# Layer norms with the means subtracted during the power, the scaling split over two engines and the second half evicted by VectorE

## The diff under test

`norm_rows` on VectorE first subtracts the means of all tiles, without waiting for `rstd`. When `rstd` is there, VectorE scales the first half of the tiles in place and ScalarE the second half, in place too. The second half of the columns is copied out of PSUM, with gain and shift, by VectorE instead of ScalarE, but in the very first norm. GpSimd adds the bias as soon as the subtractions have read `x`. Norms of one tile subtract and scale on VectorE and copy out on ScalarE. The filler matmuls ahead of the transposes become 6 instead of 10, 11 instead of 13 in the last layer's first norm, and 8 instead of 10 in its two others; the very first norm keeps its 4.

```diff
--- before.py
+++ after.py
@@ -33,7 +33,8 @@
 NG = H // GROUP
 
 
-WARM_NORM, WARM_OWN, WARM_FIRST, WARM_START, WARM_SPLIT, WARM_CROSS, WARM_MIXED = 10, 13, 4, 6, 4, 4, 4
+WARM_NORM, WARM_OWN, WARM_FIRST, WARM_START, WARM_SPLIT, WARM_CROSS, WARM_MIXED = 6, 11, 4, 6, 4, 4, 4
+WARM_LATE = 8
 WARM_QUERIES, WARM_STACKS, WARM_MAXIMA, WARM_DRAIN = 3, 5, 2, 3
 WARM_SECOND, WARM_FEED = 3, 4
 UNITS = 2
@@ -431,7 +432,8 @@
         qst_ready, zeros_ready, dve_consts = sem("qst_ready"), sem("zeros_ready"), sem("dve_consts")
         stacks_ready, masks_ready, folded = sem("stacks_ready"), sem("masks_ready"), sem("folded")
         blocks_ready = sem("blocks_ready")
-        ln_var, ln_rstd, ln_xhat, bias_added = sem("ln_var"), sem("ln_rstd"), sem("ln_xhat"), sem("bias_added")
+        ln_var, ln_rstd, ln_centred, bias_added = sem("ln_var"), sem("ln_rstd"), sem("ln_centred"), sem("bias_added")
+        ln_first, ln_last = sem("ln_first"), sem("ln_last")
         own_rows = sem("own_rows")
         max_split = Signal(sem("max_split"), lambda layer: 0 if wide(layer) else NG * UNITS)
         pv_step = Signal(sem("pv_step"), sums_of)
@@ -465,8 +467,26 @@
         def norm_wait(eng, signal, s, i):
             eng.wait_ge(signal, 3 * s + i + 1)
 
-        def tiles_before(s, i):
-            return sum(norm_tiles(layer, k) for layer in range(LAYERS) for k in range(3) if (layer, k) < (s, i))
+
+        def first_tiles(layer, i):
+            return (norm_tiles(layer, i) + 1) // 2
+
+        def last_tiles(layer, i):
+            return norm_tiles(layer, i) - first_tiles(layer, i)
+
+        def tiles_before(part, s, i):
+            return sum(part(layer, k) for layer in range(LAYERS) for k in range(3) if (layer, k) < (s, i))
+
+        def rows_scaled(eng, s, i, t):
+            n = first_tiles(s, i)
+            if t < n:
+                eng.wait_ge(ln_first, tiles_before(first_tiles, s, i) + t + 1)
+            else:
+                eng.wait_ge(ln_last, tiles_before(last_tiles, s, i) + t - n + 1)
+
+        def evicted_by_vector(s, i, half):
+
+            return half == 1 and (s, i) != (0, 0)
 
 
 
@@ -678,7 +698,7 @@
                 if (s, i) == (OWN, 0):
                     pool.wait_ge(own_rows, 1)
                 else:
-                    pool.wait_ge(ln_xhat, tiles_before(s, i) + norm_tiles(s, i))
+                    norm_wait(pool, ln_centred, s, i)
                 rows = stream(s, i)
                 pool.wait_ge(bias_in[s], 16)
                 g.tensor_tensor(rows, rows, bias[s][:, i, :].unsqueeze(1).broadcast_to([P, query_tiles(s), D]),
@@ -846,12 +866,22 @@
                 ve.tensor_scalar(var_eps[:, 0:n], mv[:, 0:n, 1], EPS, None, ALU.add).then_inc(ln_var, 1)
 
             def norm_rows(s, i):
-                norm_wait(dve, ln_rstd, s, i)
+
                 rows = stream(s, i) if i else x[:, :, :]
                 for t in range(norm_tiles(s, i)):
-                    ve.tensor_scalar(x_hat[:, t, :], rows[:, t, :], mv[:, t, 0:1], rstd[:, t:t + 1],
-                                     ALU.subtract, ALU.mult).then_inc(ln_xhat, 1)
-                mm.skip(norm_banks(s, i))
+                    last = ve.tensor_scalar(x_hat[:, t, :], rows[:, t, :], mv[:, t, 0:1], None, ALU.subtract)
+                last.then_inc(ln_centred, 1)
+                norm_wait(dve, ln_centred, s, i)
+                norm_wait(dve, ln_rstd, s, i)
+                for t in range(first_tiles(s, i)):
+                    ve.tensor_scalar(x_hat[:, t, :], x_hat[:, t, :], rstd[:, t:t + 1], None, ALU.mult).then_inc(ln_first, 1)
+                for half in range(norm_banks(s, i)):
+                    use = mm.take()
+                    if evicted_by_vector(s, i, half):
+                        use.filled(dve)
+                        ve.tensor_scalar((h_t if i else h_self)[:, 2 * P * half:2 * P * (half + 1)], use.ps[:, 0:2 * P],
+                                         vec[s][:, V_G + i:V_G + i + 1], vec[s][:, V_B + i:V_B + i + 1],
+                                         ALU.mult, ALU.add).then_inc(use.free, 1)
 
             def take_own_rows():
                 mm.skip(1)
@@ -1138,8 +1168,14 @@
                 if (s, i) in FOLD_BEFORE:
                     fold(*FOLD_BEFORE[s, i])
                 n = norm_tiles(s, i)
+                norm_wait(act, ln_centred, s, i)
+                norm_wait(act, ln_rstd, s, i)
+                for t in range(first_tiles(s, i), n):
+                    sc.activation(x_hat[:, t, :], x_hat[:, t, :], ACT.Identity, scale=rstd[:, t:t + 1]).then_inc(ln_last, 1)
                 for half in range(norm_banks(s, i)):
                     use = mm.take()
+                    if evicted_by_vector(s, i, half):
+                        continue
                     use.filled(act)
                     at = slice(2 * P * half, P * min(n, 2 * half + 2))
                     sc.activation((h_t if i else h_self)[:, at], use.ps[:, 0:at.stop - at.start], ACT.Identity,
@@ -1406,9 +1442,10 @@
                     use = mm.take()
                     use.writable(pe)
                     if half == 0:
-                        keep_warm(use.ps[:, :], {(0, 0): WARM_FIRST, (OWN, 0): WARM_OWN}.get((s, i), WARM_NORM))
+                        keep_warm(use.ps[:, :], {(0, 0): WARM_FIRST, (OWN, 0): WARM_OWN, (OWN, 1): WARM_LATE,
+                                                 (OWN, 2): WARM_LATE}.get((s, i), WARM_NORM))
                     for t in range(2 * half, min(n, 2 * half + 2)):
-                        pe.wait_ge(ln_xhat, tiles_before(s, i) + t + 1)
+                        rows_scaled(pe, s, i, t)
                         last = te.transpose(use.ps[:, P * (t % 2):P * (t % 2) + P], x_hat[:, t, :], ident)
                     last.then_inc(use.full, 1)
                     uses.append(use)
```

## The computation

```python
def layernorm(x, g, b):
    mu = jnp.mean(x, axis=-1, keepdims=True)
    var = jnp.mean((x - mu) ** 2, axis=-1, keepdims=True)
    return (x - mu) * jax.lax.rsqrt(var + EPS) * g + b

for layer in range(4):                       # head width 8, 8, 64, 64; layer 1 is causal
    h = layernorm(x, g1, b1)
    x = x + self_attention(h) @ Wo1 + bo1
    h = layernorm(x, g2, b2)
    x = x + cross_attention(h, ctx) @ Wo2 + bo2
    h = layernorm(x, g3, b3)
    x = x + feed_forward(h) + bo3            # 512 inner columns; gated in layers 0, 2 and 3
```

## Where the time went without the edit

| | before |
|---|---|
| median of 3 runs | 509.41 us (509.3 to 509.93) |
| profiled execution, its own time | 508.82 us |
| span of the profiled core (5) | 507.0 us |
| spans of the cores | 486.3 to 507.0 us |
| busy: TensorE, VectorE, ScalarE, GpSimd | 468.6, 308.6, 271.0, 188.7 us |
| granted TensorE clock: cores 0, 1, 6, 7 | 0.996, 1.000, 0.997, 1.000 |
| granted TensorE clock: cores 2, 3, 4, 5 | 0.941, 0.940, 0.941, 0.938 |

### Profiler output for the unedited kernel

The page is one execution under the profiler, slowest core; times in us unless marked ns, Lnnn a source line. Parts: engine busy times, 40 slices in busy tenths (PEclk is TensorE's granted clock), DMA queues, the critical chain, the costliest instruction groups (busy, mean ns, idle before and its releaser), DMA issues.

```text
span 507.0 us, 8074 instructions; the slowest of 8 cores (486.3 to 507.0 us)
## 1 busy us (share of the span) xinstructions
PE 468.6 (92%) x2889; PEld 278.0 (55%) x2889; DVE 308.6 (61%) x827; ACT 271.0 (53%) x507; POOL 188.7 (37%) x215
## 2 busy tenths in 40 slices
PE   3898889989999999999899999999999999899786
PEld 1343334546654444556556666666768475556654
DVE  7699885473366766372456777766741644658533
ACT  1146778344336775335577676677650343587413
POOL 5547799531300100121134655455640320134400
PEclk9899999999999999999988888888888899999999
DMA  5258310000230100040421011111000001000000
GB/s 127 97 158 221 85 63 0 3 0 1 62 123 4 43 1 1 18 150 1 155 74 41 20 24 43 43 41 43 1 1 1 0 26 59 1 1 1 1 0 6
DMA packets 13193, 22.10 MB, mean 44 GB/s; under 512 B 2786, under 2 KB 6114, under 8 KB 13154
## 3 DMA queue, kind: packets, MB, share of 16 engines
q1 hardware_dynamic: 13154, 21.58, 14.7%
HBM read 15.74 MB, written 2.16 MB: 35 GB/s over the span
## 4 chain that ended last, share of the span: by engine, by line
PE 72%; DVE 15%; issue 6%; ACT 4%; POOL 1%; DMA 1%; SPq 0%; DVEq 0%; ACTq 0%; POOLq 0%
PE pair L1381 42%; PE pv L1381 13%; PE pair L1706 8%; PE st L1381 4%; DVE m_row L911 3%; DVE att L915 2%; PE st L1551 2%; DVE k_hi L994 1%; PE pair L1412 1%; DVE probs L1048 1%; DVE c_max L1047 1%; DMA w<-in_w_q 1%; ACT probs_t L1213 1%; PE st L1600 1%; PE pair L1803 1%
## 5 line engine op out<-in xcount | busy, mean ns | idle before, releaser
L704 POOL TENSOR_TENSOR probs<-probs,r_wide 128x512 f32<-128x512 f32 x80 | 82.6, 1040 | 89.3 <-DVE r_wide L1027 88.6
L1381 PE MATMUL pair<-k_hi,q_stack 64*128 64x512 f32 (+4 forms) x182 | 62.5, 501 | 4.6 <-DVE k_hi L994 2.2
L1381 PE MATMUL pair<-zeros_bf,id_bf 128*128 128x512 bf16 x251 | 66.2, 389 | 0.4 <-ACT probs_t L1213 0.4
L1381 PE MATMUL pv<-probs_t,v 128*64 128x256 f32 (+3 forms) x576 | 59.0, 382 | 3.9 <-ACT att L1312 3.9
L674 POOL TENSOR_TENSOR rstd<-var_eps,power 128x4 f32<-128x4 f32 (+1 forms) x12 | 11.3, 944 | 129.6 <-DVE var_eps L846 129.6
L1706 PE MATMUL pair<-consts,probs 128*128 128x128 f32 x320 | 54.5, 302 | 0.0
L1023 DVE TENSOR_REDUCE m_wide<-pair 128x1 f32<-128x512 f32 x54 | 37.1, 687 | 25.6 <-PE pair L1381 25.1
L1706 PEld LDWEIGHTS pair<-consts,probs 128*128 128x128 f32 x320 | 42.2, 152 | 18.1 <-issue 10.2
L1299 ACT ACTIVATE probs<-pair,m_wide 128x512 f32<-128x512 f32 x54 | 37.3, 691 | 26.0 <-DVE m_wide L1023 25.3
L1381 PEld LDWEIGHTS pv<-probs_t,v 128*64 128x64 f32 (+1 forms) x576 | 30.9, 135 | 26.4 <-ACT att L1312 6.0
L1381 PEld LDWEIGHTS pair<-k_hi,q_stack 64*128 64x128 f32 (+1 forms) x182 | 23.6, 192 | 34.7 <-issue 24.7
(11 more groups left out here) (197 smaller groups left out, 901.6 us busy)
## 6 DMA issues: line engine op xcount, KB each, us to landing
stack_parts<-k_lo SPq DMA_DIRECT2D x16, 128.0 KB
w<-in_w_q SPq DMA_DIRECT2D x4, 512.0 KB, 4.9
w<-in_w_o SPq DMA_DIRECT2D x4, 512.0 KB, 8.1
q_stack<-q_stack SPq DMA_DIRECT2D x14, 128.0 KB, 2.4
k_lo<-k_lo SPq DMA_DIRECT2D x14, 128.0 KB, 2.3
w<-in_w_w SPq DMA_DIRECT2D x3, 512.0 KB, 7.7
w<-in_w_w SPq DMA_DIRECT2D x5, 256.0 KB, 6.9
q_stack<-stack_parts SPq DMA_DIRECT2D x8, 128.0 KB, 2.4
```

The costliest lines, as they stand in the source:

```text
L704: g.tensor_tensor(probs[:, k, :], probs[:, k, :], r_wide[:, k:k + 1].broadcast_to([P, T]), ALU.mult).then_inc(weights_scaled, 1)
L1381: return te.matmul(dst, lhs, rhs, start=start, stop=stop)
```

## Forecast, written ahead of the run

The prediction took the kernel around a norm to be bound by one serial chain, TensorE finding only filler. Savings of 3.5 + 0.6 + 0.4 less costs of 0.6 + 1.0 gave 2.9 us: forecast 506.5 us, range 503.8 to 510.3.

## On the chip

New time over old: 1.0148, so slower.

| | before | after |
|---|---|---|
| median, same chip | 509.12 us (6 runs, 507.72 to 509.93) | 515.20 us (6 runs, 514.19 to 516.81) |
| ratio, 95% interval | | 1.0148, 1.0108 to 1.0188 |
| the same on a second chip | | 1.0137, 1.0087 to 1.0187 |
| profiled execution: span of the slowest core | 507.0 us | 512.4 us |
| a core whose clock stayed full but for short stretches | 486.3 us (core 7, clock 1.000) | 491.5 us (core 3, clock 0.993) |

The account below looks back on a forecast made before the run.

Parts of the forecast that it names:

- the price of the bias addition: GpSimd's 1.26 us addition, newly beside scaling and eviction, was to cost 0.1 us in nine norms, about 1.0 us.
- The strongest counter-case of the prediction: GpSimd and VectorE hold each other up, some 0.8 us in each of ten norms: 513 us; slower had chance 0.13.
- the five norms whose consumer waits for both halves: First norm of layers 1 and 2, third of layers 0 to 2: 0.7 us saved each, 3.5 us.
- the three cross norms: Their consumer needs only the first half, so only fewer fillers help: 0.6 us saved in three norms.
- the last layer's first norm: This norm, in the last layer, was to give 0.4 us.
- the way from the power's start to the first matmul on its result: First norm of layer 1: second half ready at about 136.5 instead of 137.2, 0.7 us earlier.
- The two evictions: Behind the transposes, both halves' copies run side by side, taking 0.46 us off the second.
- The norms of one tile: The last layer's two norms of one tile were to give nothing.
- The start: VectorE is itself on the chain there; six operations and a wait for its own signal were to cost 0.6 us.
- the fear that the power and the subtractions would hold each other up: Part of the slower case: GpSimd's power and VectorE's subtractions delay each other; slower had chance 0.13.

## Looking back

### Why the prediction was wrong

**The main cause, stated outright.** The kernel became 1.5% slower (515.2 us against 509.1 us) because the change let GpSimd add the bias, 1.26 us on 128x512, as soon as the means were subtracted. It starts right behind the power, some 0.14 us ahead of VectorE's scaling, and VectorE waits for it to end: two tiles take 1.41 us instead of the 0.48 us they take without it, and 2.21 us in the first norm of layer 1, where a MEMSET of GpSimd follows the addition. With only GpSimd's wait moved, so that it adds the bias after the scaling, and all else of the change kept, the ratio to the kernel before went from 1.0137 (1.0087 to 1.0187) to 0.9922 (0.9898 to 0.9945) on one chip, and a core without long stretches at a lower clock took 481.6 us instead of 491.5 us.

**The step that failed: the price of the bias addition.** The prediction saw that the addition would run beside the scaling and put 0.1 us on it in each of nine norms, 1.0 us in all. The measured cost was ten times that. The addition lay beside the scaling in eight norms of four tiles (in the very first it came 7 us later), and the stages behind them got longer than with the late addition by 0.7 to 1.0 us six times, by 1.6 us once and by 3.2 us once, 10.1 us together, on a core without the stretch of some 160 us at a granted clock of 0.81 that some cores have in most executions. Of that about 8.0 us is the waiting itself. The rest is clock: 1.4 us in the four matmuls behind the first norm of layer 1 (3.37 us instead of 1.95 us) and some 0.7 us behind the second norm of layer 2. The strongest counter-case of the prediction held this very mechanism, GpSimd and VectorE holding each other up by some 0.8 us in each of ten norms, and 513 us; it was given too little weight, and it too named no loss of clock. A hint stood in the profile before: in the very first norm, four tiles took 1.53 us beside GpSimd's work against 1.11 us elsewhere, one of them 764 ns against a median of 340 ns.

**What the prediction lacked: the clock.** It named no price for TensorE idling longer. In the first norm of layer 1 the wait leaves TensorE 1.16 us of work in 3 us, where it had 2.51 us before, and then it runs 3.5 us at half clock (0.51 granted, 1.2 GHz). Behind the second norm of layer 1 some cores fell for far longer. Core 0 of the change was at a granted clock of 0.81 there already, fell to 0.50 for 16 us and took 29.5 us for that stage, against 23.3 us on core 6, at 0.81 too and without the fall. This is why the slowest core, 512.4 us, stands 7 us above core 6, 505.4 us. Core 2, at full clock around the same norm, fell for some 17 us and took 28.2 us, against 20.8 us on core 3. The fewer fillers are not the cause by themselves: in the kernel before with the change's fewer fillers there was no half clock behind a norm, and a core at full clock took 483.6 to 484.1 us against 485.5 to 486.4 us. Nor was the hold-up alone enough on most cores: with the old fillers and the addition beside the scaling, six of eight cores never fell, and still took 3 us more than such cores before; cores at full clock took 489.7 us in another execution. Without any stretch at 0.81 it took both.

**What was right.** The gain of the rest. It was forecast at 3.5 + 0.6 + 0.4 - 0.6 = 3.9 us ahead of the contention; without the hold-up a full-clock core went from 486.3 to 481.6 us, 4.7 us in the profiled executions, and 4.3 us by the medians of all such cores (485.9 and 481.6 us). Each half gives some 2 us of it by these medians: the fewer fillers alone 483.8 us, the split and the eviction with the old fillers 484.0 us. The terms hold one by one too, in the stages before and with the late addition: the five norms whose consumer waits for both halves gave 3.7 us (3.5 forecast), the three cross norms 0.7 us (0.6), the last layer's first norm 0.3 us (0.4). In the first norm of layer 1 the way from the power's start to the first matmul on its result fell from 3.68 us (132.79 to 136.47, core 7) to 3.11 us; 0.7 us had been forecast, 0.57 us came there. The two evictions did run side by side, 0.56 and 0.54 us, 0.22 us apart. The norms of one tile gave nothing, as said (10.7 and 10.8 us from the last layer's second to its third).

**Two smaller misses.** The start was priced at 0.6 us. There the four subtractions and two scalings held VectorE for 1.55 to 1.74 us on the eight cores (median 1.67 us), against 1.03 to 1.46 us before (median 1.45 us), so the extra operations cost about 0.2 us. What made them cheap is that an operation with one scalar took 278 ns where that with two took 340 ns. And the fear that the power and the subtractions would hold each other up was all but empty: the power on four tiles took 1.02 to 1.11 us, against 1.02 to 1.05 us before, and on a full-clock core the subtractions took 268 to 282 ns each.

**Left open.** Why the half clock lasted 3.5 us behind the first norm of layer 1 and some 13 to 17 us behind its second, and why only some cores fell at the second: TensorE of core 3 worked 1.07 of 3.5 us there and kept its clock. How many fillers would carry the clock over the hold-up was not tried. With the old fillers and the addition beside the scaling two cores in a stretch at 0.81 fell to 0.50 all the same, one for 10 us some 7 us behind the second norm of layer 1, the other for 7 us where no norm was near.

### To carry to other kernels

When an engine's wait is loosened, look at what its released work will run beside, not only at what it read: GpSimd's addition was off the chain at one place and cost 0.9 us a time at another, some 1.2 us earlier. Work of GpSimd on the buffer belongs beside VectorE's copies out of PSUM (0.54 us with and without it) or ScalarE's work, not beside VectorE's `tensor_scalar` from SBUF to SBUF. Fillers can be cut only as far as the gap behind them stays short; here a serial chain that got longer behind fewer fillers was paid twice, the second time in clock.

### What the runs showed of the hardware that was not expected

- VectorE's `tensor_scalar` on 128x128 float32 took 278 ns with one scalar operand and 340 ns with two; four in a row took 0.87 and 1.11 us. Splitting a fused operation is thus cheaper than twice its time.
- The hold-up lasts to the end of GpSimd's instruction: a scaling took 1.21 us behind an addition of 1.26 us that had begun 0.14 us before, 0.40 us behind one of 0.45 us that had begun 0.13 us before, and both ended 0.08 to 0.09 us behind the addition; without one it took 0.27 to 0.29 us. A MEMSET of 0.94 us on 32 partitions did the same. ScalarE's scalings took 0.69 us beside the addition and without it.
- The power on 128x4 (1.02 us) and four `tensor_scalar` of VectorE ran beside each other at full pace, so not every instruction of GpSimd holds VectorE up.
- With the change, TensorE's fall to half clock behind the second norm of layer 1 lasted some 13 to 17 us, on cores at full clock and on one at 0.81; behind the first norm of layer 1 it lasted 3.5 us.
